# Attention on one core: transposed scores made by TensorE itself, maxima fed in as contraction rows, all batches in one pipeline

### What does this kernel compute?

```python
x = x + s * g                              # x: 4 batches x 512 tokens x 256, from the first layer
xn = _layernorm(x, axis=-1)
# attention: 16 heads of 16
kqv = x @ Wqkv + bqkv
q, k, v = ...                              # (named k, q, v in this order in Wqkv)
scores = jnp.einsum('bsnh,btnh->bnst', k, q) / math.sqrt(HEAD_SIZE)
scores = jnp.triu(scores) + -10000.0 * jnp.tril(ones, k=-1)
attn = jax.nn.softmax(scores, axis=2)      # over s
out = jnp.einsum('bnkq,bknh->bqnh', attn, v)
return out.reshape(b, s, 256) @ Wo + bo
# and then: x = x + s * silu(mixture of 32 experts)
```

### What was edited?

The one attention phase becomes three. The constants are made as before, with three new bf16 ones (`pick`, `after`, `before`) doubled by DMA into the upper 64 partitions. A projection phase makes q, k and v of all four batches and stores the high and low parts of q and k in DRAM. A heads phase runs 32 pairs of heads, of all batches, in one sequence of slots.

The two heads of a pair sit in partitions 0 to 63 and 64 to 127 of the stacked operand, which SyncE fills by six DMAs per pair from DRAM. In a slot TensorE makes the scores of pair s, each with two mask matmuls in place of one, and VectorE takes maxima from them and nothing else. The negated maxima of two pairs, split in a high and a low part, are transposed, copied out, stored to DRAM and loaded as two more contraction rows of the stacked operand. Four slots later TensorE makes the scores of that pair again, transposed and with the maxima already subtracted (`sums`), and ScalarE takes the exponential straight into the operand of the products with v: the transposes of probabilities and the copies behind them are gone. A column of ones in v gives the row sums, so ScalarE's accumulation is gone too. The products are combined with the masked shares on GpSimd. The output projection of a batch runs as one step between slots and has one PSUM buffer, `pm`, for all its parts.

```diff
...
-                def transposes(u):
-                    h, i = divmod(u, CPB)
-                    pe.wait_ge(exp_done, b * UNITS + u + 1)
-                    if u == 0:
-                        pe.wait_ge(s1_done, b + 1)
-                    if u >= 3:
-                        pe.wait_ge(*taken(b, u - 3))
-                    for j in range(i + 1):
-                        last = pe.transpose(tp[u % 3][:, j * P:(j + 1) * P], pe_[:, u % 4, j * P:(j + 1) * P], ident[:, :])
-                    last.then_inc(tp_done, 1)
...
+            for n, (b, m) in enumerate(units):
+                rows = slice(m % KT * P, (m % KT + 1) * P)
+                sp.wait_ge(hi_done, n + 1)
+                sp.dma_start(qk_d[b, 1 + m // KT, rows, :], hi[:, n % R, :].bitcast(F32)).then_inc(stored[n % R], 16)
+                sp.wait_ge(lo_done, n + 1)
+                sp.dma_start(qk_d[b, 3 * (m // KT), rows, :], lo[:, n % R, :].bitcast(F32)).then_inc(stored[n % R], 16)
...
+            for b in range(BATCH):
+                for m in range(NM):
+                    project(NM * b + m, b, m)
+                    if m == 1 and b:
+                        later_values(b - 1)
+                values(b)
+            later_values(BATCH - 1)
...
+        S = 8
+        LAG = 4
+        QROWS, BROWS = 3 * HW, 3 * HW + 2
+        OFF, WIDTH = (0, 512, 1024, 896), 1280
...
+        SLOTS = NPAIR + LAG + 6
+        hb = lambda e: HALF * e
+        quad = [P, CPB, GROUP, HW]
+
+        def group_at(s, lag):
+
+            g, odd = divmod(s - 1 - lag, 2)
+            return g if odd == 0 and 0 <= g < NGROUP else None
+
+        def batch_at(s, lag):
+            b, r = divmod(s - (PB - 1) - lag, PB)
+            return b if r == 0 and 0 <= b < BATCH else None
+
+        LAG_PV, LAG_TURN, LAG_OUT = LAG + 1, LAG + 2, LAG + 4
+            def stack_pair(p):
+                b, h = divmod(2 * p, HN)
+                wait(sp, sums_done, 6 * (p - S + 1))
+                for e in range(2):
+                    rows = slice((h + e) * HW, (h + e + 1) * HW)
+                    for copy, (q, k) in enumerate(((1, 2), (0, 2), (1, 3))):
+                        at = hb(e) + copy * HW
+                        sp.dma_start(stack[at:at + HW, p % S, :, :].bitcast(F32),
+                                     qk_d[b, q:k + 1:k - q, rows, :].rearrange("s r t -> r s t")).then_inc(stacked[p % S], 16)
+
+            def store_rows(g):
+                sp.wait_ge(nmt_done, g + 1)
+                sp.dma_start(nm_d[g], nmt[:, g % 2, :]).then_inc(nmt_out, 16)
+
+            def load_rows(g):
+                sp.wait_ge(nmt_out, 16 * (g + 1))
+                for i in range(GROUP):
+                    p, e = 2 * g + i // 2, i % 2
+                    sp.dma_start(stack[hb(e) + QROWS:hb(e) + BROWS, p % S, 0, :].bitcast(F32).rearrange("z (c t) -> z c t", t=P),
+                                 nm_d[g].rearrange("(z c h) t -> z c h t", z=2, h=GROUP)[:, :, i, :]).then_inc(nm_rows[p % S], 16)
+
+            for p in range(3):
+                stack_pair(p)
+            for s in range(SLOTS + 1):
+                if s + 3 < NPAIR:
+                    stack_pair(s + 3)
+                g = group_at(s, 1)
+                if g is not None:
+                    store_rows(g)
+                    load_rows(g)
...
+            def scores(p, i):
+                n = (i + 1) * P
+                if i == 0:
+                    pe.wait_ge(stacked[p % S], 96 * (p // S + 1))
+                u = [(p * CPB + i) * 2 + e for e in range(2)]
+                for e in range(2):
+                    wait(pe, max_done, u[e] - 2)
+                for z in range(2):
+                    for e in range(2):
+                        r = slice(hb(e), hb(e) + HALF)
+                        pe.matmul(sa[u[e] % 3][:, i * P:n], pick[r, z, :], after[r, z, :], start=(z == 0), stop=False,
+                                  skip_group_check=True)
+                for e in range(2):
+                    r = slice(hb(e), hb(e) + QROWS)
+                    pe.matmul(sa[u[e] % 3][:, 0:n], stack[r, p % S, 0, i * P:n], stack[r, p % S, 1, 0:n], start=False, stop=True,
+                              skip_group_check=True).then_inc(score_done, 1)
+
+            def sums(p, step):
+                if step == 0:
+                    pe.wait_ge(nm_rows[p % S], 32 * (p // S + 1))
+                u = [(p * 3 + step) * 2 + e for e in range(2)]
+                parts = ((0, 0),), ((1, 0), (3, 384)), ((2, 0),)
+                for e in range(2):
+                    wait(pe, exp_done, u[e] - 2)
+                for k, (j, at) in enumerate(parts[step]):
+                    for z in range(2):
+                        for e in range(2):
+                            r = slice(hb(e), hb(e) + HALF)
+                            pe.matmul(st[u[e] % 3][:, at:at + P], pick[r, z, :], before[r, z, :], start=(k == 0 and z == 0),
+                                      stop=False, skip_group_check=True)
+                    for e in range(2):
+                        r = slice(hb(e), hb(e) + BROWS)
+                        last = pe.matmul(st[u[e] % 3][:, at:at + SEQ - j * P], stack[r, p % S, 1, j * P:(j + 1) * P],
+                                         stack[r, p % S, 0, j * P:SEQ], start=False, stop=True, skip_group_check=True)
+                        if k == len(parts[step]) - 1:
+                            last.then_inc(sums_done, 1)
+
+            def turn_rows(g):
+                pe.wait_ge(nmhl_done, 2 * g + 2)
+                wait(pe, ot_done, 4 * (batches_before(g)))
+                wait(pe, nmt_done, g)
+                pe.transpose(pm[0:2 * CPB * GROUP, 0:P], nm_hl[:, :, :, :].rearrange("p z c h -> p (z c h)"), ident[:, :])\
+                  .then_inc(nmturned, 1)
...
+            for s in range(SLOTS):
+                g = group_at(s, 1)
+                if g is not None:
+                    turn_rows(g)
+                for i in range(CPB):
+                    if s < NPAIR:
+                        scores(s, i)
+                    if i < 3 and 0 <= s - LAG < NPAIR:
+                        sums(s - LAG, i)
+                    if i == 0:
+                        g = group_at(s, LAG_PV)
+                        if g is not None:
+                            products(g)
+                    if i == 1:
+                        g = group_at(s, LAG_PV)
+                        if g is not None:
+                            turn_back(g)
+                b = batch_at(s, LAG_OUT)
+                if b is not None:
+                    output(b)
...
+            def exps(p, step, e):
+                u = (p * 3 + step) * 2 + e
+                g = p // 2
+                act.wait_ge(sums_done, u + 1)
+                if step == 0:
+                    wait(act, pv_done, g - 1)
+                n, at = ((512, 0), (512, 512), (256, 1024))[step]
+                act.activation(pt_[:, g % 2 * GROUP + p % 2 * 2 + e, at:at + n], st[u % 3][:, 0:n], ACT.Exp).then_inc(exp_done, 1)
...
+            dve.memset(stack[:, :, :, :].bitcast(F32), 1.0).then_inc(cleared, 1)
+
+            def maxima(p, i, e):
+                u = (p * CPB + i) * 2 + e
+                g = p // 2
+                dve.wait_ge(score_done, u + 1)
+                h = p % 2 * 2 + e
+                dve.reduce_max(mx[:, g % 2, i, h:h + 1], sa[u % 3][:, 0:(i + 1) * P], AX.X).then_inc(max_done, 1)
...
```

More of the change, by code:

```diff
@@ L1172, with attention_constants_phase @@
 MASK_SCORE = 10000.0
-def attention_constants_phase(nc, ident_b, block_b, head_mask, later, ones, count, floor):
+BF = mybir.dt.bfloat16
+HALF = P // 2
+def attention_constants_phase(nc, pick, after, before, later, ones, count, floor):
     with ExitStack() as ctx:
         sem = ctx.enter_context(phase_semaphores(nc, "ac"))
-        s1, s2 = sem("ready"), sem("count")
+        filled, counted, doubled = sem("filled"), sem("counted"), sem("doubled")
         ci = ctx.enter_context(nc.sbuf_tensor("ac_ci", [P, CPB], mybir.dt.int32))
@@ L1186, in _ @@
         def _(pool):
[L1187 to L1195, removed]
@@ L1197, in _ @@
-            pool.affine_select(out=later[:, :], in_=later[:, :], compare_op=ALU.is_ge, fill=0.0, base=-1,
[L1198 to L1204, removed]
+            for m, value in ((pick, 0.0), (after, 0.0), (before, 0.0)):
+                pool.memset(m[0:HALF, :, :], value).then_inc(filled, 1)
@@ new lines, in _ @@
+            for m, value in ((later, 1.0), (ones, 1.0), (floor, MASK_SCORE)):
+                pool.memset(m[:, :], value).then_inc(filled, 1)
+            pool.wait_ge(filled, 6)
+            pool.affine_select(out=pick[0:HALF, :, :], in_=pick[0:HALF, :, :], compare_op=ALU.not_equal, fill=1.0, base=0,
+                               pattern=[[HALF, 2], [-1, P]], channel_multiplier=1).then_inc(filled, 1)
+            pool.affine_select(out=after[0:HALF, :, :], in_=after[0:HALF, :, :], compare_op=ALU.is_ge, fill=MASKED, base=0,
```

(193 more changed lines are left out.)

412 lines of the change are left out of this document (213 added, 199 removed).

### Where does the old version spend its time?

How to read it: one execution, slowest core, us unless ns; L and a number is a source line. 1 busy time by engine, 2 the same in 40 slices (tenths; PEclk the granted TensorE clock), 3 DMA queues, 4 the chain that set the end, 5 groups by cost and what they waited for, 6 DMA issues and landing times. The chain is left out here.

```text
span 2138.6 us, 43385 instructions
## 1 busy us (share of the span) xinstructions
PE 1915.8 (90%) x12992; PEld 1615.6 (76%) x12992; DVE 1505.6 (70%) x3056; ACT 1451.9 (68%) x2595; POOL 750.7 (35%) x721
## 2 busy tenths in 40 slices
PE   5996299999999999999999982899999399999997
PEld 4885278888888888888888872666665288888886
DVE  5334678899988889898888975568667366545454
ACT  4334289999999999999999971678768144322222
POOL 0001047777777777777777781000000000000000
PEclk9999599999999999999999995899999699999999
DMA  3000311111111111111111104222222154323131
GB/s 99 10 20 18 102 32 46 40 45 42 43 44 35 45 40 42 44 45 45 35 38 42 36 17 134 54 45 41 58 43 39 42 163 126 92 60 93 59 93 59
DMA packets 125696, 117.84 MB, mean 55 GB/s; under 512 B 51216, under 2 KB 97296, under 8 KB 125456
## 3 DMA queue, kind: packets, MB, share of 16 engines
q1 hardware_dynamic: 117168, 108.50, 19.1%
q10 hardware_dynamic: 8448, 8.39, 1.2%
HBM read 92.43 MB, written 11.80 MB: 49 GB/s over the span
## 5 line engine op out<-in xcount | busy, mean ns | idle before, releaser
L964 DVE SCALAR_TENSOR_TENSOR ssm_y<-ssm_px,ssm_prm,ssm_y 128x511 f32<-128x511 f32 (+2 forms) x384 | 286.7, 747 | 14.9 <-ACT ssm_y L885 5.9
L328 ACT ACTIVATE moe_h_hi<-moe_h 128x512 fp32r<-128x512 f32 x96 | 60.6, 632 | 222.7 <-DVE moe_h L381 222.7
L1070 POOL TENSOR_TENSOR ssm_h_lo<-ssm_t,ssm_h_hi 128x512 fp32r<-128x512 f32 x128 | 165.6, 1294 | 102.1 <-ACT ssm_h_hi L931 102.1
L982 DVE SCALAR_TENSOR_TENSOR ssm_m_t<-ssm_pd,cb_m 128x512 f32<-128x512 f32 x256 | 175.5, 685 | 13.9 <-ACT ssm_pd L905 11.2
L1058 POOL TENSOR_TENSOR ssm_t<-ssm_t 128x384 f32<-128x384 f32 x128 | 129.5, 1012 | 122.2 <-DVE ssm_t L1018 122.2
L1076 POOL TENSOR_TENSOR sq_acc<-sq_acc,ssm_sq 128x512 f32<-128x512 f32 x128 | 165.7, 1295 | 0.1
L905 ACT ACT_TABLE_LOAD x128 | 164.2, 1283 | 2.3
L892 ACT ACT_TABLE_LOAD x127 | 162.9, 1283 | 2.2
L1064 POOL TENSOR_TENSOR ssm_t<-ssm_t,ssm_sg 128x512 f32<-128x512 f32 x128 | 164.0, 1282 | 0.1
L1531 ACT ACTIVATE at_pe_<-at_sc,at_nm 128x128 f32<-128x128 f32 (+3 forms) x256 | 136.3, 546 | 40.5 <-DVE at_nm L1613 36.9
L905 ACT ACTIVATE ssm_pd<-ssm_pd 128x512 f32<-128x512 f32 x256 | 149.0, 582 | 7.9 <-PE ssm_pd L807 2.4
(11 more groups left out here) (303 smaller groups left out, 6063.4 us busy)
## 6 DMA issues: line engine op xcount, KB each, us to landing
ssm_er<-ecum SPq DMA_DIRECT2D x256, 96.0 KB, 2.7
at_stack<-at_split SPq DMA_DIRECT2D x192, 64.0 KB, 2.3
moe_wb<-w_tok SPq DMA_DIRECT2D x64, 192.0 KB, 2.8
ssm_w_raw<-in_w_xg SPq DMA_DIRECT2D x16, 512.0 KB, 3.6
moe_wb<-w_tok SPq DMA_DIRECT2D x64, 128.0 KB, 3.0
ssm_wo_raw<-in_w_out SPq DMA_DIRECT2D x16, 257.0 KB, 3.1
moe_wb<-w_tok SPq DMA_DIRECT2D x64, 64.0 KB, 2.5
moe_w_raw<-in_f_gate SPq DMA_DIRECT2D x12, 256.0 KB, 2.8
```

The source lines that it names most:

```text
L964: dve.scalar_tensor_tensor(y[:, j % 2, i:SEQ], px[:, 0:SEQ - i], prm[:, j, 3 - i:4 - i], y[:, j % 2, i:SEQ], ALU.mult, ALU.add).then_inc(t ...
L982: dve.scalar_tensor_tensor(m_t[:, j % R, e, :], pd[:, :], 1.0, cb_m[:, c:c + CPB, :].rearrange("p c i -> p (c i)"), ALU.min, ALU.mult)\
L1070: pool.tensor_tensor(h_lo[:, j % 2, :], h[:, j % R, :], h_hi[:, j % 2, :].bitcast(F32), ALU.subtract)\
```

### How fast was the old version?

| | |
|---|---|
| median of 3 runs | 2140.96 us (2140.0 to 2141.39) |
| the profiled execution | 2140.31 us, span 2138.6 us, mean granted clock 0.958 |
| busy over the span | PE 90%, DVE 70%, ACT 68%, POOL 35% |
| 1440 to 1500 us, inside the attention, busy of 60 us | PE 57.7, DVE 44.8, ACT 52.0, POOL 2.9 |
| 1660 to 1680 us, end of the attention and router | PE 11.1 of 20, granted clock 0.74 |

### What was expected?

SyncE's DMA issue was taken to bound a pair: 32 pairs at 6.9 us (221), 45 for extra slots, filling and last output, constants 6, projections 67, give 339 against 340 us. Forecast 2137 us, range 2092 to 2182.

### Did it help?

Slower: a run takes 4.4% more time than it did.

The kernel became slower: 2235.07 us (median of 4 runs, 2233.03 to 2237.99) against 2141.18 us for the kernel before on the same chip, a ratio of 1.044 (95% interval 1.0421 to 1.0458). That is 94 us more, far outside the predicted range of 2092 to 2182 us.

What follows compares the result with a forecast made beforehand.

Steps and rivals of the forecast that it cites:

- That SyncE bounds a pair at 6.8 us, so that it takes 6.9: Pair loop: six stacking DMAs at 0.66 us cost 4.0, the rows' issues 2.8; 6.9 us a pair was taken.
- That VectorE's maxima, about 4 us a pair, are hidden: Pair loop: VectorE's maxima, scaled from 0.692 us for 512 columns, come to about 4 us and add no time.
- The projection of all batches alone, about 67 us: Phase ahead of the pair loop: projections of all batches with their weights' load, overlapping nothing, about 67 us.
- Four extra slots, filling and the last output, about 45 us: Around the pair loop: four extra slots, filling the pipeline and the last output add about 45 us.
- The strongest way to the slower side: Pair loop: row halves don't overlap, waits on three score buffers add; 8.2 us a pair, 2180 us; slower 0.44.

### Why was the prediction wrong?

**The main cause.** The attention took 434.9 us, where the prediction added up 339 and left the pace of the pair loop to decide. A pair of heads took 8.4 us instead of the 6.9 forecast: 48 us over 32 pairs, half of the 96 that were missed. Filling, output steps and emptying add 33 us (78 instead of 45), the projections 15 (81.6 instead of 67). The pace was lost to TensorE waiting for VectorE at fixed places of its program and to the half clock that came with these waits. With the turn of the maxima (their transpose by TensorE) moved, the products spread over the slot and TensorE kept busy while it waited, a pair took 6.4 us and the kernel 2172.2 us instead of 2235.1, 63 us less.

**Against the kernel before** the 95 us add up in another way. The projections of all batches stand in front, so the first scores came 101.6 us after the start of attention instead of 27.0: 75 us later. Most of that is time moved: the kernel before lost 57 us at its three batch boundaries, where it emptied its pipeline and made the next projections and the output projection, and these are gone. The loop got slower itself: 16.8 us for four heads instead of 14.8, 16 times, 32 us. All that is left (the filling, the output steps, the emptying) went from 340.0 - 27.0 - 237 - 57 = 19 us to 434.9 - 101.6 - 269 = 64, 45 more. 75 - 57 + 32 + 45 are the 95. With the projections of three batches left out the changed kernel took 2184.2 us instead of 2235.1, 51 us less: the loop hides next to nothing of them.

**That SyncE bounds a pair at 6.8 us, so that it takes 6.9: wrong, and the step that cost most.** SyncE was not the bound: its stacking DMAs went out in 0.46 us where 0.66 had been assumed, its issues for two pairs with the store's landing took 9.7 us (4.8 a pair), and after the first stack TensorE never waited for a DMA. With the products spread and the same DMAs, single periods (two pairs, four heads) took 12.24 us, 6.1 a pair. What I had not read out of the diff was the order of TensorE's program. The turn of the maxima stood at the head of a slot, directly behind the last scores that it depends on, so TensorE waited about 2 us for VectorE in 13 of the 16 periods. The products stood as one block between the first and the second scores, and VectorE idled 5 us while they ran. With the turn moved behind the products the kernel took 2208.3 us, with the products spread over the slot as well 2182.0. With the clock held at 1.00 by extra matmuls in both orders (37 in a period in the old one, 16 in the better one) a period took 14.9 and 12.7 us.

**The clock was missing from the sum.** All terms were taken at full clock. The loop ran at a granted clock of 0.67, because TensorE waited so often; the products took 4.40 us instead of 2.36, and a period 16.8 us where it took 14.65 behind an output step, with the clock at 1.0 until behind its products. Extra matmuls without use, at places where TensorE waited, brought the clock to 1.00 and the kernel from 2235.1 to 2202.7 us: 32 us, as much as the loop's whole loss against the old one. The Trainium skill, "TensorE: Matmul & The Clock Gate", Part 1, says that the throttled level is the default and that activity releases it; the trace agrees, with 0.50 in the idle stretch and 1.00 once the waits were filled.

**That VectorE's maxima, about 4 us a pair, are hidden: the size was right, the hiding was not.** VectorE was busy 7.9 us per two pairs. But TensorE waited for it nearly throughout, for the turn and for free score buffers (26.7 and 26.3 us in the loop). An engine with slack on average still sets the pace at the points where another waits for its last result.

**The projection of all batches alone, about 67 us: too low by 15.** It took 81.6 us. In each batch TensorE idled 3.9 us (2.9 in the last) until GpSimd had added up the later values of v, and behind the first of these gaps 5.3 us of matmuls ran at a clock of 0.54. How much of the 15 us this explains was not tried.

**Four extra slots, filling and the last output, about 45 us: too low by 33.** With the constants at 6.7 us (6 forecast) the rest came to 434.9 - 6.7 - 81.6 - 269 = 78 us. The stack, twice as large, was cleared in 6.88 us by VectorE before the first load could start, and first scores came 13 us after the phase began. An output step, a chain of four products and copies through one PSUM buffer, took 12.6 us and lengthened its period by 8 to 10, three times. With 33 us more here, 15 more for the projections and a pair at 6.4 us, the prediction's sum would have given 371 us against 340: that is why the kernel stayed 32 us slower than before even when its loop was mended.

**The strongest way to the slower side** (row halves that don't overlap, and waits on three score buffers) had nearly the right pace, 8.2 us a pair, in part by luck, and gave 2180 us, as the other terms were too low there as well. The waits for score buffers came (26.3 us). The halves do overlap: at full clock four fills of 128 columns and two score products of 384 columns took 0.37 us (1512.57 to 1512.94 us). By an estimate from the extra matmuls of 256 columns, sixteen of which started within 1.65 us at full clock, 0.11 us apart, the same 1,280 columns one after another take 0.55 us. The Trainium skill, "TensorEngine Tiling (Array Packing)", Key Properties, says that different tiles can load weights and multiply in parallel, and this trace agrees, though the gain is short of a factor of two.

**What stays open.** Even with the better order and the full clock a period takes 12.2 us, against 7.8 of VectorE's work and 10.0 of TensorE's; which of the remaining waits for score and sum buffers holds it was not tried. Nor was a projection phase that runs beside the loop. How the loss of the first order divides between the wait at the head and the block of products was not separated at the full clock.

### What carries over to other kernels?

When work is pulled out of a loop into a phase of its own, its whole length goes on the path: count it first, here 75 us until the first scores, set against it what leaves the loop, here 57 us at the batch boundaries, and ask what the loop must gain to pay for the rest. In a program that runs in order, look at where each step stands and whose last result it needs, not only at busy times: a step that needs a fresh result belongs behind work that doesn't. And if waits thin out TensorE's work, take its durations at the lower clock too, and fill the waits, if need be with matmuls whose result nobody reads.

### What did the runs show of the hardware?

- Useless matmuls can shorten a kernel: some 4 us of them per two slots, in waits, took 2235.1 us to 2202.7, by keeping the granted clock at 1.00 instead of about 0.70. The same in the better ordered loop took 2182.0 to 2172.2.
- A loop whose clock fell in some periods and held in others varied from run to run: with the products spread, four runs took 2175.13 to 2194.75 us, the longer the lower the run's mean granted clock (0.933 to 0.923), with single periods of 12.24 us at a clock of 1.00 and of 13.77 at 0.88. With extra matmuls four runs lay within 2168.38 to 2175.35.
- A stacking DMA of the same 64 KB went out in 0.46 us from DRAM, where it took 0.66 us from SBUF at the start of the attention before. Whether the source alone makes the difference was not tried.
